# Slots without LSTM steps: two masks to VectorE, two value rows of W1 to a free PSUM bank, and a new order of work

**Profiler page.** The page is one execution under the profiler, slowest core; times in us unless marked ns, Lnnn a source line. Parts: engine busy times, 40 slices in busy tenths (PEclk is TensorE's granted clock), DMA queues, the critical chain, the costliest instruction groups (busy, mean ns, idle before and its releaser), DMA issues.

```text
span 4234.0 us, 142362 instructions
## 1 busy us (share of the span) xinstructions
PE 4096.5 (97%) x55996; PEld 2911.8 (69%) x55996; DVE 3219.5 (76%) x11427; ACT 2790.9 (66%) x8600; POOL 1776.4 (42%) x2639
## 2 busy tenths in 40 slices
PE   8996999999999999999999999999999999999998
PEld 6775767767667666676676767767667666676666
DVE  4445888888887888878888788888888888876554
ACT  3333677676676776767667677676676766767775
POOL 0002444444444444444444444444444444445553
PEclk6556999999999999999999999999999999999998
DMA  5001334333333433433433343343343343334341
GB/s 187 32 23 51 102 96 133 104 100 121 119 101 107 132 107 97 137 106 92 129 120 94 117 123 101 97 142 106 97 132 102 100 125 121 94 112 138 120 132 53
DMA packets 313610, 455.37 MB, mean 108 GB/s; under 512 B 213488, under 2 KB 241392, under 8 KB 299632
## 3 DMA queue, kind: packets, MB, share of 16 engines
q1 hardware_dynamic: 312944, 446.26, 34.6%
HBM read 380.01 MB, written 66.19 MB: 105 GB/s over the span
## 4 chain that ended last, share of the span: by engine, by line
PE 65%; DVE 13%; ACT 7%; issue 4%; POOL 3%; DVEq 0%; POOLq 0%; ACTq 0%
PE mm L924 15%; PE gates L177 14%; PE st L1026 7%; PE st L1003 4%; PE st L995 4%; PE pt L967 4%; PE st L953 4%; PE tt L936 3%; PE dd L983 3%; PE pt L1053 3%; PE dd L1026 3%; ACT pr L1237 2%; PE pt L1061 2%; POOL rsd L850 1%; DVE u L1538 1%
## 5 line engine op out<-in xcount | busy, mean ns | idle before, releaser
L791 POOL TENSOR_TENSOR turned<-raw,rotl 128x256 f32<-128x256 f32 x768 | 672.6, 888 | 1118.4 <-issue 572.3
L924 PE MATMUL mm<-wqkv,xa 128*128 128x512 f32 x2304 | 1103.2, 602 | 0.6 <-DVE xa L1417 0.6
L177 PE MATMUL gates<-whp,hist 128*6 128x256 bf16 x21504 | 742.5, 273 | 20.9 <-DVE hist L219 0.6
L1237 ACT ACTIVATE pr<-st,nb,qn 128x128 f32<-128x128 f32 x1536 | 687.4, 467 | 35.1 <-DVE nb L1492 32.4
L924 PEld LDWEIGHTS mm<-wqkv,xa 128*128 128x128 f32 x2304 | 394.4, 191 | 324.7 <-issue 311.4
L177 PEld LDWEIGHTS gates<-whp,hist 128*6 128x6 bf16 x21504 | 438.7, 85 | 255.1 <-DVE hist L219 165.8
L184 ACT ACTIVATE state<-gsum 128x16 f32<-128x16 f32 x896 | 191.6, 214 | 460.0 <-DVE gsum L196 453.8
L192 DVE STREAM_TRANSPOSE turns<-gates 128x256 f32<-128x256 f32 x896 | 400.6, 447 | 76.7 <-PE gates L177 49.7
L188 ACT ACTIVATE gates<-state 128x4 f32<-128x4 f32 x1032 | 181.3, 176 | 302.3 <-DVE state L206 302.3
L1026 PE MATMUL st<-xnT,w 128*128 128x128 f32 x2688 | 347.2, 282 | 1.9 <-ACT xnT L1186 0.9
L1026 PEld LDWEIGHTS st<-xnT,w 128*128 128x128 f32 x2688 | 314.4, 192 | 46.8 <-issue 41.4
(11 more groups left out here) (107 smaller groups left out, 8282.3 us busy)
## 6 DMA issues: line engine op xcount, KB each, us to landing
wqkv<-in_Wqkv SPq DMA_DIRECT2D x288, 512.0 KB, 4.6
w<-in_W SPq DMA_DIRECT2D x48, 1408.0 KB, 6.3
wo<-in_Wo SPq DMA_DIRECT2D x48, 1024.0 KB, 4.9
w<-in_W SPq DMA_DIRECT2D x48, 768.0 KB, 4.6
kT<-k_windows SPq DMA_DIRECT2D x96, 256.0 KB, 5.6
va<-v_windows SPq DMA_DIRECT2D x96, 256.0 KB, 5.7
k_windows<-kT SPq DMA_DIRECT2D x96, 256.0 KB, 4.1
v_windows<-vb SPq DMA_DIRECT2D x96, 256.0 KB, 4.6
```

Source lines behind the costliest of these rows:

```text
L177: last = nc.tensor.matmul(g[j * QUAD:j * QUAD + PARTS * BATCH, 0:GM * QUAD].rearrange("p (m c) -> p m c", c=QUAD), self.parts(t - 1, k), w ...
L791: ins = nc.gpsimd.tensor_tensor(dst[:, :, a, :], src[:, :, 1 - a, :], tab[:, :, a, :].broadcast_to([P, 8, HALF]), ALU.mult)
L924: ins = nc.tensor.matmul(mm[c % 2][:, :], shifted(xa, y.b, k), wqkv[:, c, k, :], start=(k == 1), stop=(k == 0))
L1237: ins = nc.scalar.activation(pr[:, q, n * TILE:(n + 1) * TILE], columns(st[q % 2], n), ACT.Exp, bias=nb[:, at:at + 1], scale=qn[:, x.b, he ...
```

**Old kernel.**

| what | before |
|---|---|
| median of 3 runs | 4236.12 us (4235.53 to 4237.19) |
| the profiled execution: time, span | 4235.78 us, 4234.0 us |
| busy: PE, DVE, ACT, POOL (share of the span) | 97%, 76%, 66%, 42% |
| in 360 us of the last chunk (3860 to 4220 us): PE, DVE, ACT, POOL | 322.12, 206.08, 248.81, 191.07 us |
| idle of ACT before the masks' copies in that stretch | 24.6 us, of which 24.3 behind DVE's `u` |

**Task.**

```python
def attn_layer(x, Wqkv, qs, ksc, Wo):
    q, k, v = jnp.split(x @ Wqkv, 3, -1)          # heads split off
    q = l2norm(q) * qs; k = l2norm(k) * ksc
    q = q * cos * scale + rotate_half(q) * sin * scale
    k = k * cos / scale + rotate_half(k) * sin / scale
    return local_attention(q, k, v) @ Wo          # masked softmax over own and previous window

def ffn_layer(x, g, bln, W1, b1, W2, b2):
    xn = (x - mean) / sqrt(var + 1e-5) * g + bln
    a, gate = jnp.split(xn @ W1 + b1, 2, -1)
    return a * gelu(gate) @ W2 + b2

x0 = x
x = lstm(x, cond)
for i in range(6):
    x = attn_layer(shift_tokens(x), ...) + x
    x = ffn_layer(shift_tokens(x), ...) + x
return x0 + x
```

**Change tried.** In slots without LSTM steps, the masks of heads' quarters 2 and 3 are written by VectorE instead of ScalarE; the value rows 2 and 3 of W1 go to the bank `gates` instead of `dd`, so that `mult` of rows 0 and 1 waits for three value rows instead of five; and the order of work changes on GpSimd, TensorE, ScalarE and VectorE. Slots with LSTM steps keep their sequence.

```diff
--- before.py
+++ after.py
@@ -872,25 +872,25 @@
                     seeds(4, SLOTS)
                     v_copy(y, 5)
                 else:
+                    edge_a(x)
                     rot_table(x)
                     turn(y, 0, 0)
                     turn(y, 0, 1)
+                    edge_b(x)
                     turn(y, 1, 0)
                     turn(y, 1, 1)
-                    edge_a(x)
                     norm(y, 0)
                     norm(y, 1)
-                    edge_b(x)
                     turn(y, 2, 0)
                     turn(y, 2, 1)
+                    turn(y, 3, 0)
                     rstd(x)
-                    turn(y, 3, 0)
                     turn(y, 3, 1)
                     norm(y, 2)
                     norm(y, 3)
                     v_copy(y, 4)
+                    edge_b_keep(x)
                     v_copy(y, 5)
-                    edge_b_keep(x)
 
             passes(pool, slot, prologue)
 
@@ -1040,8 +1040,10 @@
                 def w1_val(x, j):
                     if j == 0:
                         act_dd.wait(pe, x, 2)
-                    bank, at = (dd, j) if j < 4 else (st[1], j - 2)
-                    pe_val.inc(w1_rows(bank, at, j, j == 0))
+                    if j == 2 and not steps.n:
+                        pe.wait_ge(lstm.h_parts, STEPS + 1)
+                    bank, at = (st[1], j - 2) if j == 4 else (gates, j) if j >= 2 and not steps.n else (dd, j)
+                    pe_val.inc(w1_rows(bank, at, j, j == 0 or (j == 2 and not steps.n)))
 
                 @present
                 def w2_first(x, m):
@@ -1131,9 +1133,9 @@
                     qkv(y, 2, 1)
                     qkv(y, 2, 0)
                     qkv(y, 3, 1)
-                    qkv(y, 3, 0)
                     values(x, 0)
                     turn_p(x, 2)
+                    qkv(y, 3, 0)
                     turn_qk(y, 0)
                     turn_p(x, 3)
                     wo_first(x, 0)
@@ -1159,8 +1161,8 @@
                     w1_val(x, 1)
                     w1_val(x, 2)
                     w1_val(x, 3)
+                    turn_qk(y, 3)
                     qkv(y, 5, 0)
-                    turn_qk(y, 3)
                     w2_first(x, 0)
                     w2_first(x, 1)
                     w2_last(x, 0)
@@ -1360,12 +1362,10 @@
                     exp(x, 1, 1)
                     exp(x, 1, 2)
                     exp(x, 1, 3)
-                    mask_seed(x, 2)
-                    mask_seed(x, 3)
                     square(y, 0)
+                    square(y, 1)
                     take_p(x, 0)
                     raw_copy(y, 0)
-                    square(y, 1)
                     raw_copy(y, 1)
                     take_p(x, 1)
                     exp(x, 2, 0)
@@ -1378,28 +1378,28 @@
                     exp(x, 3, 3)
                     take_o(x, 0)
                     take_p(x, 2)
-                    take_p(x, 3)
                     square(y, 2)
                     raw_copy(y, 2)
+                    take_p(x, 3)
                     square(y, 3)
+                    raw_copy(y, 3)
+                    take_turned(y, 0)
                     take_o(x, 1)
-                    take_turned(y, 0)
                     take_turned(y, 1)
-                    raw_copy(y, 3)
                     normalised(x, 0)
                     normalised(x, 1)
-                    take_turned(y, 2)
                     gelu(x, 0)
                     gelu(x, 1)
                     gelu(x, 2)
                     gelu(x, 3)
+                    gelu(x, 4)
+                    take_turned(y, 2)
                     mask_seed(y, 0)
-                    gelu(x, 4)
                     gelu(x, 5)
+                    take_v(y, 4)
+                    take_v(y, 5)
+                    take_turned(y, 3)
                     mask_seed(y, 1)
-                    take_v(y, 4)
-                    take_turned(y, 3)
-                    take_v(y, 5)
 
             passes(act, slot, prologue)
 
@@ -1480,6 +1480,12 @@
                     qk_in.inc(nc.vector.tensor_tensor(dst, dst, kn[:, hs].rearrange("p (h o) -> p h o", o=1).broadcast_to([P, 8, DHEAD]), ALU.mult))
 
                 @present
+                def mask_seed(x, q):
+                    act_st.wait(dve, x, q - 1)
+                    n = 1 if x.c else 0
+                    act_mask.inc(nc.vector.tensor_copy(st[q % 2][:, :].rearrange("p (g n) -> p g n", g=HG), mask2[:, n:n + 1, :].broadcast_to([P, HG, TILE])))
+
+                @present
                 def row_max(x, q):
                     pe_st.wait(dve, x, q + 1)
                     max_done.inc(nc.vector.tensor_reduce(mx[:, HG * q:HG * q + HG], heads(st[q % 2][:, :], HG), AX_X, ALU.max))
@@ -1530,11 +1536,13 @@
                     if j < 4:
                         act_gel.wait(dve, x, j + 1)
                         if j == 0:
+                            pe_val.wait(dve, x, 5 if steps.n else 3)
+                        elif j == 2 and not steps.n:
                             pe_val.wait(dve, x, 5)
                     elif j == 4:
                         act_gel.wait(dve, x, 6)
                     w = P if j < FULL else FTAIL
-                    bank, at = (dd, j) if j < 4 else (st[1], 2 if j == 4 else 1)
+                    bank, at = (st[1], 2 if j == 4 else 1) if j >= 4 else (gates, j) if j >= 2 and not steps.n else (dd, j)
                     dve_mul.inc(nc.vector.scalar_tensor_tensor(u[0:w, j, :], columns(bank, at)[0:w, :], vec[0:w, B1A + j:B1A + j + 1], gel[0:w, j, :],
                                                                ALU.add, ALU.mult))
 
@@ -1684,23 +1692,26 @@
                     row_bias(x, 1)
                     row_inv(x, 0)
                     row_scale(x, 0)
+                    mask_seed(x, 2)
+                    mask_seed(x, 3)
                     row_inv(x, 1)
                     row_scale(x, 1)
                     row_max(x, 2)
                     row_bias(x, 2)
+                    rot_mul(y, 0)
                     row_max(x, 3)
-                    rot_mul(y, 0)
                     row_bias(x, 3)
-                    fin_add(y, 0)
+                    rot_sum(y, 0)
                     row_inv(x, 2)
                     row_scale(x, 2)
-                    rot_sum(y, 0)
+                    fin_add(y, 0)
                     row_inv(x, 3)
                     row_scale(x, 3)
                     rot_mul(y, 1)
-                    fin_add(y, 1)
                     rot_sum(y, 1)
                     rot_mul(y, 2)
+                    rot_mul(y, 3)
+                    fin_add(y, 1)
                     rot_sum(y, 2)
                     fin_scale(y, 1)
                     add_attention(x, 0)
@@ -1709,9 +1720,8 @@
                     aggr(x)
                     fin_add(y, 2)
                     standardise(x)
-                    rot_mul(y, 3)
+                    rot_sum(y, 3)
                     fin_add(y, 3)
-                    rot_sum(y, 3)
                     fin_scale(y, 3)
                     mult(x, 0)
                     mult(x, 1)
```

**Outcome.** The kernel needs nearly the same time, 0.24% less.

The changed kernel takes 4226.88 us (median of 11 runs, 4224.15 to 4227.73), the kernel before 4236.23 us (11 runs beside it). The ratio is 0.9976, 95% interval 0.9968 to 0.9984: 9.35 us faster. The profiled execution took 4227.16 us, with a span of 4225.4 us against 4234.0.

What follows compares the result with a forecast made beforehand. The prediction took ScalarE's exponentials and masks to bound the slot's middle, then VectorE's row behind the scores. Masks 0.3 us and bank at most 0.1 us gave 0.35 us a slot, about 4.2 us in all: 4232 us, range 4224 to 4239.

Steps and rivals of the forecast that it cites:

- The masks, forecast 0.3 us: Middle of a last-chunk slot: with masks on VectorE, the last one finishes and the second scores start about 0.3 us sooner.
- The free bank is worth 0.1 us at most: End of a slot: products of rows 0 and 1 start about a microsecond sooner, but W2 gains 0.1 us at most.
- That stretch moves up by those 0.3 us and is hardly shorter: Second scores to last weights' transpose: as many VectorE operations, almost without a gap, so it starts 0.3 us sooner, hardly shorter.
- ScalarE itself is relieved of 1.15 us, but I do not expect that to be paid out: Middle of a slot: ScalarE loses two masks, 1.15 us, without further gain; if all of it showed, 4222 us.
- Only the twelve slots of the last chunk change: Scope of the forecast: twelve slots of 34.59 us, about 415 us in all, and no other slot changes.
- The way to the slower side: VectorE's rotation of piece 3 waits for ScalarE's last raw copy, delaying the attention sum 1.0 us: about 4244 us; slower, chance 0.11.

**Why the prediction held, and where it was wrong.**

The time fell by 9.35 us, from 4236.23 to 4226.88 us, inside the range of 4224 to 4239 us, but the gain was more than twice the 4.2 us forecast, and at 0.24% it went past the 0.2% beyond which the chance had been put at 0.2. The main cause: each slot of the last chunk became 0.894 us shorter, by three gains that all lie on TensorE's path. Masks written by VectorE start the second scores 0.28 us sooner; the free bank shortens the way from W1 through W2 by 0.30 us; and one projection moved on TensorE, once the masks had left ScalarE, shortens the way from the second scores to the output projection by 0.28 us (0.32 us with the 0.05 us that the masks bring there by themselves). Weights 0 to 3 below are the attention weights of the heads' four quarters, which VectorE scales, TensorE transposes and ScalarE then copies.

- **The masks, forecast 0.3 us: right.** The price taken was 0.70 us for a VectorE operation of that size; the copy of a mask took 0.69 us. The stretch between the two scores went from 6.798 to 6.518 us, and with the masks alone moved to VectorE the kernel took 4232.04 us.
- **"The free bank is worth 0.1 us at most": the term was mis-sized; it measured 0.30 us.** The argument was that W2, which waits for VectorE's products, started only 0.09 us after the end of the transposes in front of it. But where nothing holds TensorE, a row starts before the end of the one in front; by the starts, 0.69 us against 0.43, W2 was held for 0.26 us in that slot. With the free bank the products end 0.41 us before W2 starts, not 0.14 us, and its weights are loaded from 0.30 us before its first matmul, not 0.03 us. The mean way from W1 to W2 went from 6.511 to 6.297 us, and that from W2 to the next scores from 2.859 to 2.770 us; whether the second part is the earlier load was not taken apart. With the value rows alone put back in the old bank they were back at 6.508 and 2.861 us, and the kernel took 4230.35 us. The Trainium skill, page "TensorE: Matmul & The Clock Gate", section "Architectural detail: the array is 16× 32×32, not 1× 128×128", says that TensorE's queue can pull weight loads ahead of matmuls in flight; the trace agrees with its 0.30 us, where the products that W2 reads were done in time.
- **"That stretch moves up by those 0.3 us and is hardly shorter": right for the masks, wrong for the change.** The stretch is that from the second scores to the transpose of the last weights, and VectorE's row of operations was taken to set its end. With masks and bank changed and the old order kept it is indeed 8.041 us up to the output projection, against 8.086 before. But VectorE did not set its end: in that kernel weights 2 were ready 5.42 us after the start of the second scores (5.83 us before), and TensorE, busy with a projection, came to them 0.72 us later; then it waited 0.34 us for ScalarE's copy of their transpose. The changed order takes the transpose first and runs half of the projection during the copy: 7.763 us. With this one move undone the stretch was 8.038 us and the kernel took 4229.88 us. The forecast saw the 0.34 us wait and did not ask what TensorE could do in it.
- **"ScalarE itself is relieved of 1.15 us, but I do not expect that to be paid out": true in the old order, in part false in the new one.** With the whole change but the masks on ScalarE the kernel took 4236.65 us, as long as before: 0.28 us were lost in front of the second scores and 0.60 us behind them. The new order puts a second square in front of ScalarE's copy of the first transposed weights. With the masks on ScalarE too, the late copy made the transpose of weights 1 wait 0.43 us, and the scaling of weights 2 fell beside a GpSimd operation and took 1.15 to 1.3 us instead of 0.70. With the square put back as well, 0.41 of the 0.60 us return, and the kernel took 4231.94 us. For the remaining 0.19 us the trace shows ScalarE's exponentials holding VectorE for 0.37 us in front of weights 2, and these holding TensorE for 0.17 us; no run tests this alone.
- **"Only the twelve slots of the last chunk change": wrong.** The slot that opens the stage has no LSTM steps either. It has only the next tile's work, and the second square in front of the first raw copy makes TensorE wait 1.27 us for that copy; the first scores come 26.76 us after the first projection, not 24.38 us, and the trace after that slot is 2.21 us behind. With all but the masks changed it was 26.59 us, and 24.28 us with the second square put back behind the first raw copy.
- **The way to the slower side** did not come about. VectorE does wait 0.93 us for ScalarE's last raw copy, ahead of the rotation of piece 3, but the way from the output projection to the next W1 is 10.347 us, against 10.335 before.

That the time stayed inside the range owes something to luck: a slot gained 0.894 us where 0.35 us was forecast, the last slot gained 1.61 us, which was not taken apart, and the opening slot, which the forecast left out, took back about 2 us.

**What to carry to other kernels.**

Where an engine waits for a copy of its own last result, look for independent work that can stand between the two; half of a projection, moved by two places, filled 0.34 us of wait in each slot. The relief of one engine was paid out here only where the order on the engine that sets the end could use it: the new order brought 0.27 us a slot with the masks moved, and without that move it lost all that the bank had gained, most of it by the place of one square. And a sequence shared by slots of different kinds has to be read for each kind: the place of that square cost 2.3 us in the slot that has nothing to hide it behind.

**What the hardware showed that was not expected.**

A wait on TensorE cost more than the idle time listed for it. The four transposes of weights 3 start 0.94 us after the transposes in front of them when they wait for ScalarE's copy (3992.68 to 3993.62, old order with masks and bank changed), and 0.43 us after them when they don't (3994.39 to 3994.82, changed kernel). That is 0.51 us for a wait listed as 0.34 us: the listing counts from the modelled end of the row in front, and the row that nothing holds starts 0.17 us before that end (3994.82 against 3994.99). So a wait of 0.3 us that is removed can bring 0.5 us on that engine, and one listed as 0.09 us was worth 0.26 us.

VectorE's scaling of weights took 0.69 or 0.70 us in the changed kernel, and longer where it ran beside GpSimd's rotation: 1.15 us with the masks on ScalarE in the new order, 0.97 us in the kernel before. In both it ended 0.54 to 0.55 us after GpSimd's operation (3998.21 and 3997.67; 3995.80 and 3995.25), as if most of it had run only then. So what GpSimd runs at the time may set the length of an operation on VectorE; no run tests this alone.
